# One-hot products for part of the last expert's rows, and last-stage groups of 2 and 4 tiles

**Profiler page.** One profiled execution on the slowest core, in us unless ns is written; L12 is line 12 of the kernel. 1 busy time (PEld: TensorE's weight loads), 2 busy tenths in 40 slices (PEclk: granted clock), 3 DMA queues, 4 the chain that ended last, 5 costly groups with the idle time before them and its releaser, 6 DMA issues.

```text
span 345.8 us, 5679 instructions
## 1 busy us (share of the span) xinstructions
PE 271.2 (78%) x1621; PEld 195.7 (57%) x1621; DVE 223.0 (64%) x792; ACT 172.4 (50%) x511; POOL 153.2 (44%) x161
## 2 busy tenths in 40 slices
PE   2497879999999999740069999999940199999994
PEld 1164546666666667430048888888740146777754
DVE  3989869999898998840045456665522785875233
ACT  3356748777777876430025434334300367656740
POOL 3222131867677686677500555555751632231000
PEclk9879989999999999955569999999985579999999
DMA  7979745333433311011140443233113533111112
GB/s 230 240 190 212 218 137 146 115 113 126 162 128 107 117 40 34 31 50 55 47 117 30 141 129 126 83 120 115 48 38 125 180 97 109 40 30 30 33 30 61
DMA packets 41323, 36.15 MB, mean 105 GB/s; under 512 B 3457, under 2 KB 37010, under 8 KB 41293
## 3 DMA queue, kind: packets, MB, share of 16 engines
q1 hardware_dynamic: 33740, 27.11, 27.5%
q0 software_dynamic: 3328, 6.59, 5.6%
q10 hardware_dynamic: 4224, 2.10, 2.0%
HBM read 20.16 MB, written 15.99 MB: 105 GB/s over the span
## 4 chain that ended last, share of the span: by engine, by line
PE 62%; DVE 13%; issue 8%; DMA 6%; POOL 6%; ACT 2%; SPq 1%; POOLq 0%; DVEq 0%; ACTq 0%
PE ps L1228 9%; PE ps L1240 9%; PE ps L1281 9%; PE ps L1273 9%; PE ps L1073 5%; POOL slots L442 3%; PE ps L1123 3%; PE ps L1206 3%; DMA xs<-slots 2%; PE ps L1067 2%; PE ps L1156 2%; DVE qab L885 2%; PE ps L1082 2%; PE ps L1083 2%; DMA ac<-pairs 1%
## 5 line engine op out<-in xcount | busy, mean ns | idle before, releaser
L442 POOL DMA_INDIRECT slots<-xa,row_u x64 | 64.5, 1007 | 28.4 <-issue 15.1
L492 POOL DMA_INDIRECT pairs<-ys,slot_tok x40 | 41.2, 1031 | 49.0 <-issue 29.7
L615 ACT ACTIVATE hid<-ps,bcol 128x384 f32<-128x384 f32 x64 | 30.4, 525 | 63.9 <-PE ps L1228 63.5
L1240 PEld LDWEIGHTS ps<-w,hid 128*128 128x128 f32 x320 | 39.7, 192 | 2.3 <-issue 1.0
L1240 PE MATMUL ps<-w,hid 128*128 128x128 f32 x320 | 40.0, 275 | 0.7 <-issue 0.7
L1228 PE MATMUL ps<-xeT,w 128*128 128x256 f32 (+1 forms) x128 | 39.9, 441 | 0.4 <-DVE xeT L932 0.4
L1281 PEld LDWEIGHTS ps<-f,hid 128*128 128x128 f32 x256 | 31.0, 192 | 10.4 <-ACT hid L645 6.4
L1273 PE MATMUL ps<-hT,f 128*128 128x512 f32 x64 | 34.2, 640 | 1.5 <-ACT hT L633 1.5
L1281 PE MATMUL ps<-f,hid 128*128 128x128 f32 x256 | 32.9, 278 | 0.8 <-ACT hid L645 0.8
L645 ACT ACTIVATE hid<-ps,vec 128x512 f32<-128x512 f32 x32 | 21.9, 684 | 22.8 <-PE ps L1273 22.8
L918 DVE TENSOR_SCALAR xs<-xs 128x128 f32<-128x128 f32 x40 | 8.7, 294 | 32.9 <-DMA xs<-slots 32.9
(11 more groups left out here) (159 smaller groups left out, 594.5 us busy)
## 6 DMA issues: line engine op xcount, KB each, us to landing
w<-in_w SPq DMA_DIRECT2D x16, 256.0 KB, 4.4
pairs<-res SPq DMA_DIRECT2D x8, 512.0 KB, 4.1
ac<-pairs SPq DMA_DIRECT2D x8, 512.0 KB, 3.9
slots<-empty SPq DMA_DIRECT2D x8, 330.0 KB, 7.5
xs<-slots SPq DMA_DIRECT2D x8, 330.0 KB, 4.1
x<-in_x SPq DMA_DIRECT2D x4, 512.0 KB, 6.7
out<-res ACTq DMA_DIRECT2D x8, 256.0 KB, 2.2
rows<-mod_rows SPq DMA_DIRECT2D x14, 128.0 KB, 3.3
```

The source lines that it names most:

```text
L442: pool.indirect_dma_start(slot_d[:, :], bass.IndirectOffsetOnAxis(row_u[:, t, k:k + 1], 0), xa[:, t, :], None, bounds_check=SLOTS - 1, oob ...
L492: pool.indirect_dma_start(pair_d[:, :], bass.IndirectOffsetOnAxis(slot_tok[q][:, t:t + 1], 0), ys[q][:, t, :], None, bounds_check=TOPK * T ...
L615: act.activation(hid[:, q, k, a:b], ps[:, 2 + 2 * (k % 2) + i, 0:b - a], ACT.Gelu, bias=bcol[:, q, k:k + 1]).then_inc(gelu_ok, 1)
L1240: ins = pe.matmul(ps[:, 6 + i, at:at + P], hid[:, q, k, P * t:P * t + P], w2[:, q, k, :], start=(k == 0), stop=(k == HB - 1))
```

**Old kernel.**

| what | before |
|---|---|
| median of three runs | 347.06 us (346.89 to 348.39) |
| the profiled execution's own time | 347.6 us |
| its span in the trace | 345.8 us |
| mean granted clock of TensorE | 0.906 |
| TensorE matmul busy | 271.2 us, 78% |
| VectorE busy | 223.0 us, 64% |
| ScalarE busy | 172.4 us, 50% |
| GpSimd busy | 153.2 us, 44% |

**Reference program.**

```python
def moe(x, ...):                       # all in float32, 4096 tokens of 128, 8 experts, top 2
    probs = softmax(xf @ router_W + router_b)
    topk_probs, topk_idx = top_k(probs, 2); topk_probs /= topk_probs.sum(-1)
    for eid in range(8):
        idx = first 640 (token, choice) pairs routed to eid      # CAPACITY
        tok, choice = idx // 2, idx % 2
        h = gelu(xf[tok] @ W1[eid] + b1[eid]) @ W2[eid] + b2[eid]
        out = out.at[tok].add(gate[:, None] * h)
...
x = x + ga * block(layernorm(x) * (1 + ca) + sa)       # attention, then moe, each with its residual
h = layernorm(x) * (1 + cb) + sb
x = x + gb * (gelu(h @ w1 + b1) @ w2 + b2)             # FFN, 128 -> 512 -> 128
return x                                               # (16, 256, 128)
```

**Modification.** The last stage has eleven groups, of 2, 2, 2, 2, 4, 4, 4, 4, 4, 2 and 2 token tiles. For the first three of them, six tiles or 768 tokens, the last expert's rows do not go through `pairs`: VectorE compares a row of the 768 token numbers with the token number of each slot and multiplies by the slot's gate, five times 128x768, and TensorE multiplies these matrices with the ungated outputs of the expert, ten products per group. The indirect DMAs of the last expert skip the slots of those tokens, whose indices are moved out of bounds. The loads of the first three groups wait for the scatters of the experts up to the seventh, those of the other groups for all. VectorE adds the choices and the products of the first three groups; GpSimd adds the choices of the others, and it computes the first group's power between the last expert's fourth and fifth scatter. The matrices lie in the memory of `xa`, whose last use is over by then, and the row of token numbers is loaded over a table of the attention.

```diff
+FFN_TILES = (2, 2, 2, 2, 4, 4, 4, 4, 4, 2, 2)
+FFN = tuple((sum(FFN_TILES[:i]), n) for i, n in enumerate(FFN_TILES))
+HEADG = 3
+HEADT = sum(FFN_TILES[:HEADG])
+LAST = EXPERTS - 1
...
+        head_row = konst[:, K_KTAB:K_KTAB + HEADT * P]
+        hot_rows = xa[:, :, :].rearrange("p t c -> p (t c)")[:, 0:ST * HEADT * P].rearrange("p (s n) -> p s n", s=ST)
+
+        def head_ps(g):
+
+            return ps[:, (1, 6, 7)[g], 0:FFN[g][1] * P].rearrange("p (t c) -> p t c", c=C)
+
+        def batches(g):
+
+            t, n = FFN[g]
+            return slice(t // TPB, (t + n) // TPB)
...
+                if e == 1:
+                    sp.wait_ge(qab_ok, BATCH)
+                    sp.dma_start(head_row, head_d.to_broadcast([P, HEADT * P])).then_inc(ld_const, 16)
...
             for q in range(2):
-                sp.wait_ge(added[q], 16 * ST * EXPERTS // 2)
-
-            for g in range(NSUP):
+                sp.wait_ge(added[q], 16 * ST * (EXPERTS - 2) // 2)
+            sp.wait_ge(added_late[0], 16 * ST)
+
+            for g, (t, n) in enumerate(FFN):
                 q = g % 2
-                if g == 2:
-                    sp.wait_ge(first_sum, 1)
-                wait(sp, ysum_ok, g - 2)
-                n = TOPK * SUPT * P
-                sp.dma_start(ac[:, q, :, :, :].rearrange("p t k c -> p t (k c)"),
-                             pair_d[n * g:n * g + n, :].rearrange("(t p k) c -> p t (k c)", p=P, k=TOPK)).then_inc(ld_ac[q], 16)
-
-            sp.wait_ge(st_out, 16 * NSUP)
+                if g == HEADG:
+                    sp.wait_ge(added_late[1], 16 * ST)
+                if g >= 2:
+                    sp.wait_ge(head_step, 2 * min(g - 2, HEADG - 1) + 1)
+                wait(sp, ysum_ok, g - 1 - HEADG)
+                a, b = TOPK * t * P, TOPK * (t + n) * P
+                sp.dma_start(ac[:, q, 0:n, :, :].rearrange("p t k c -> p t (k c)"),
+                             pair_d[a:b, :].rearrange("(t p k) c -> p t (k c)", p=P, k=TOPK)).then_inc(ld_ac[q], 16)
...
+            def add_choices(g):
+
+                q, n = g % 2, FFN[g][1]
+                pool.wait_ge(ld_ac[q], 16 * (g // 2) + 16)
+                wait(pool, ga_step, g - 1)
+                pool.tensor_tensor(ysum[:, q, 0:n, :], ac[:, q, 0:n, 0, :], ac[:, q, 0:n, 1, :], ALU.add).then_inc(ysum_ok, 1)
+
+            def group_scale(g):
+
+                n = FFN[g][1]
+                pool.wait_ge(var2_ok, g + 1)
+                wait(pool, xh2_ok, g - 1)
+                pool.tensor_tensor(rstd2[:, g % 2, 0:n], var2[:, 0:n], power[:, 0:n], ALU.pow).then_inc(rstd2_ok, 1)
...
-                                                bounds_check=TOPK * TOKENS - 1, oob_is_err=False).then_inc(added[q], 16)
-
-            def add_choices(g):
-
-                q = g % 2
-                pool.wait_ge(ld_ac[q], 16 * (g // 2) + 16)
-                wait(pool, ga_step, g - 1)
-                pool.tensor_tensor(ysum[:, q, :, :], ac[:, q, :, 0, :], ac[:, q, :, 1, :], ALU.add).then_inc(ysum_ok, 1)
-
-            for g in range(NSUP):
-                if g + 1 < NSUP:
-                    add_choices(g + 1)
-                pool.wait_ge(var2_ok, g + 1)
-                wait(pool, xh2_ok, g - 1)
-                pool.tensor_tensor(rstd2[:, g % 2, :], var2[:, :], power[:, 0:SUPT], ALU.pow).then_inc(rstd2_ok, 1)
+                                                bounds_check=TOPK * TOKENS - 1, oob_is_err=False)\
+                            .then_inc(added_late[e - LAST + 1] if e >= LAST - 1 else added[q], 16)
+                        if e == LAST and t == ST - 2:
+                            group_scale(0)
+
+            for g in range(1, len(FFN)):
+                if g >= HEADG:
+                    add_choices(g)
+                group_scale(g)
...
+                    if e == LAST:
+                        dve.tensor_scalar(slot_far[:, :], slot_id[:, q, :], TOPK * HEADT * P - 0.5, FAR, ALU.is_lt, ALU.mult).then_inc(last_step, 1)
+                        dve.wait_ge(last_step, ST + 2)
+                        dve.tensor_tensor(slot_tok[q][:, :], slot_id[:, q, :], slot_far[:, :], ALU.add).then_inc(slot_tok_ok, 1)
+                    else:
+                        dve.tensor_copy(slot_tok[q][:, :], slot_id[:, q, :]).then_inc(slot_tok_ok, 1)
...
+            def last_hot_rows():
+
+                dve.wait_ge(slot_gate_ok, EXPERTS)
+                dve.tensor_scalar(last_gate[:, :], slot_gate[:, LAST % 2, :], 0.5, None, ALU.add).then_inc(last_step, 1)
+                dve.wait_ge(last_step, 1)
+                dve.wait_ge(ld_const, 32)
+                dve.wait_ge(x_plus, NSUP)
+                for t in range(ST):
+                    dve.tensor_scalar(hot_rows[:, t, :], head_row, xs[LAST % 2][:, t, ID:ID + 1], last_gate[:, t:t + 1],
+                                      ALU.is_equal, ALU.mult).then_inc(last_step, 1)
+
+            last_hot_rows()
             for i in range(2):
-                gated(EXPERTS - 1, 1, i)
-
-            def group_in(g, q):
-
-                if g == 0:
-                    dve.wait_ge(ld_ac[0], 16)
-                    dve.tensor_tensor(ysum[:, 0, :, :], ac[:, 0, :, 0, :], ac[:, 0, :, 1, :], ALU.add).then_inc(first_sum, 1)
-                    dve.wait_ge(first_sum, 1)
-                    dve.wait_ge(x_plus, NSUP)
-                wait(dve, ysum_ok, g)
-                by_batch = ysum[:, q, :, :].rearrange("p (b t) c -> p b t c", b=2)
-                dve.tensor_tensor(by_batch, by_batch, ga_rows[:, 2 * g:2 * g + 2, :].unsqueeze(2).to_broadcast([P, 2, TPB, C]),
+                gated(LAST, LAST % 2, i)
+
+            def group_sum(g):
+
+                q, n = g % 2, FFN[g][1]
+                dve.wait_ge(ld_ac[q], 16 * (g // 2) + 16)
+                dve.tensor_tensor(ysum[:, q, 0:n, :], ac[:, q, 0:n, 0, :], ac[:, q, 0:n, 1, :], ALU.add).then_inc(head_step, 1)
+                dve.wait_ge(head_step, 2 * g + 1)
+                dve.wait_ge(head_mm, g + 1)
+                dve.tensor_tensor(ysum[:, q, 0:n, :], head_ps(g), ysum[:, q, 0:n, :], ALU.add).then_inc(head_step, 1)
+
+            def group_rows(g):
+
+                q, (first, n) = g % 2, FFN[g]
+                if g < HEADG:
+                    dve.wait_ge(head_step, 2 * g + 2)
+                else:
+                    dve.wait_ge(ysum_ok, g + 1 - HEADG)
+                by_batch = ysum[:, q, 0:n, :].rearrange("p (b t) c -> p b t c", t=TPB)
+                dve.tensor_tensor(by_batch, by_batch, ga_rows[:, batches(g), :].unsqueeze(2).to_broadcast([P, n // TPB, TPB, C]),
                                   ALU.mult).then_inc(ys_gated, 1)
                 dve.wait_ge(ys_gated, g + 1)
-                dve.tensor_tensor(x[:, g * SUPT:(g + 1) * SUPT, :], ysum[:, q, :, :], x[:, g * SUPT:(g + 1) * SUPT, :],
-                                  ALU.add).then_inc(ga_step, 1)
+                dve.tensor_tensor(x[:, first:first + n, :], ysum[:, q, 0:n, :], x[:, first:first + n, :], ALU.add).then_inc(ga_step, 1)
+
+            def group_stats(g):
+
+                q, (first, n) = g % 2, FFN[g]
                 dve.wait_ge(ga_step, g + 1)
-                for t in range(SUPT):
-                    dve.bn_stats(stat2[:, t, :], x[:, g * SUPT + t, :]).then_inc(stat2_ok, 1)
-                dve.wait_ge(stat2_ok, SUPT * (g + 1))
+                for t in range(n):
+                    dve.bn_stats(stat2[:, t, :], x[:, first + t, :]).then_inc(stat2_ok, 1)
+                dve.wait_ge(stat2_ok, first + n)
                 dve.memset(spare[:, 0:1], 0.0)
-                for t in range(SUPT):
+                wait(dve, nmr2_ok, g)
+                for t in range(n):
                     dve.bn_aggr(mv2[:, t, :], stat2[:, t, :]).then_inc(mv2_ok, 1)
-                dve.wait_ge(mv2_ok, SUPT * (g + 1))
+                dve.wait_ge(mv2_ok, first + n)
                 wait(dve, rstd2_ok, g)
-                dve.tensor_scalar(var2[:, :], mv2[:, :, 1], 1e-5, None, ALU.add).then_inc(var2_ok, 1)
-
-                wait(dve, hT_ok, 2 * (g - 1))
-                dve.tensor_scalar(modc[:, q, :, :], modT[:, 2 * g:2 * g + 2, :], 1.0, None, ALU.mult).then_inc(modc_ok, 1)
-
+                dve.tensor_scalar(var2[:, 0:n], mv2[:, 0:n, 1], 1e-5, None, ALU.add).then_inc(var2_ok, 1)
+
+                if g >= 2:
+                    dve.wait_ge(hT_ok, batches(g - 2).stop)
+                dve.tensor_scalar(modc[:, q, 0:n // TPB, :], modT[:, batches(g), :], 1.0, None, ALU.mult).then_inc(modc_ok, 1)
+
+            def group_shift(g):
+
+                q, n = g % 2, FFN[g][1]
                 dve.wait_ge(rstd2_ok, g + 1)
-                dve.scalar_tensor_tensor(out=nmr2[:, q, :], in0=mv2[:, :, 0], scalar=-1.0, in1=rstd2[:, q, :],
+                dve.scalar_tensor_tensor(out=nmr2[:, q, 0:n], in0=mv2[:, 0:n, 0], scalar=-1.0, in1=rstd2[:, q, 0:n],
                                          op0=ALU.mult, op1=ALU.mult).then_inc(nmr2_ok, 1)
 
-            def result(g, q):
-
+            def result(g):
+
```

(152 more changed lines are left out.)

**Forecast.** Bound by a chain on which TensorE idles ahead of the last stage: first up product 12 us earlier, some 3 us given back by clock and drain, some 4.5 us lost, net about 10.5 us; 336.5 us expected, between 332.5 and 341.5.

**Effect.** Change in run time: -3.1%.

The changed kernel takes 336.67 us (335.34 to 337.40), against 347.24 us of the kernel before on the same chip: a ratio of 0.969, 95% interval 0.9656 to 0.9724. The profiled execution took 336.0 us, its span is 334.1 us instead of 345.8 us.

What follows compares the result with a forecast made beforehand.

Steps and rivals of the forecast that it cites:

- a head 12 us shorter: Last expert to last stage: first up product at about 264.3 us instead of 276.14 us, 12 us earlier.
- a stage 1.5 us longer: Last stage: small groups and the fourth group's wait cost some 4.5 us, clock and drain give back some 3 us.
- Early load: Ahead of the last stage: first loads wait only for the expert before, about 253.5 us; 256 KB there at about 257 us.
- The builds on VectorE: Ahead of the last expert's bias: five 128x768 builds, about 1 us each, move the bias from 252.78 to about 253.8 us.
- The products: After the last expert's matmuls: thirty one-hot products at 0.235 us keep TensorE busy; first group's ten end near 257.6 us.
- The clock: Last stage, before at first at half clock: a better clock and the halved drain together give back some 3 us.
- The small groups: Last stage: small groups, together with the fourth group's wait for all scatters, cost some 4.5 us.
- the shorter drain: End of the kernel: a drain of half the size, together with the better clock, gives back some 3 us.
- The fourth group: Last stage: it still waits for all scatters; together with the small groups this costs some 4.5 us.
- The way to a slower kernel: Small groups' fixed costs starve TensorE at head and tail: stage 14 us longer, kernel 349 us; chance of slower 0.03.

**Why the prediction was right in its sum, and which of its sizes missed.**

The main cause is the wait that went away. The changed kernel took 336.67 us instead of 347.24 us; with the first load made to wait again for the last expert's scatters (and the first group's power moved behind the fifth of them), and the one-hot products and the small groups kept, it took 343.04 us, at a ratio of 0.990 instead of 0.969. From the last expert's bias to the last stage's first up product took 23.36 us before and 10.36 us after. These 13.0 us divide into three, each read from one execution of a kernel with parts left out: not waiting gives 7.85 us (18.21 us with the wait put back), the smaller first group 5.38 us (17.98 us with the small groups and neither builds, products nor early load; 1.07 us of it is an operation of VectorE that no longer meets one of GpSimd, see the last section), and the one-hot part takes back 0.23 us (18.21 minus 17.98). With the early load and the old groups of four tiles the kernel took 340.88 us, a ratio of 0.985, and the head was 7.90 us shorter than before, so that the worth of the early load in the head does not hang on the size of the groups.

The forecast was 336.5 us, made of a head 12 us shorter and a stage 1.5 us longer. The steps, one by one:

- Early load. The prediction put it at about 253.5 us and its data at 257 us, and the first up product at 264.3 us. The trace has 254.02, 257.18 and 263.28 us. The prediction also had the power of the first group's normalisation, on GpSimd, behind the last expert's fourth scatter, and that is where the chain now runs: GpSimd is through that scatter at 259.82 us, the variance is there at 259.99 us. Counted from the bias, the first up product was forecast 10.5 us later (264.3 minus 253.8) and came 10.36 us later, so nearly all of the 1.0 us by which the head came out better is the next step's.
- The builds on VectorE. This step failed by its size: from the bias additions, 0.42 us for 256 elements and 0.56 us for 384, the prediction took 1 us for 768 and delayed the bias by 1 us. Five builds took 3.18 us in all, 0.64 us each, and the bias started at 252.92 instead of 252.78 us. The additions of this kernel grow by 0.27 us from 256 to 512 elements (0.42 to 0.69 us), the builds by 0.13 us from 512 to 768 (medians of 0.548 and 0.679 us): an operation of two tensors was the wrong row for one of a single tensor with two scalars per partition. (The builds of 512 elements are those of the kernel with groups of four.) The Trainium skill, "VectorE: DVE Perf Modes", section "What auto-detection actually checks", says that a faster mode is taken when a single source and the destination are in SBUF and their outermost sizes are both even or equal; the slopes agree, 0.51 ns per element for the builds and 1.05 ns for the additions.
- The products. Thirty at 0.235 us were foreseen, 6.97 us were measured, 0.232 us each, all of it in time in which TensorE had been idle.
- The clock. That the products would keep it up was half right. TensorE stood mostly idle from 261.5 to 263.3 us; the granted clock was 1.00 to 264.6 us and then 0.50 to 268.0 us, in the first group: 3.4 us of the stage, against 5.3 us before. With six products instead of thirty it was at 0.50 for 6.3 us of the stage, the stage was 1.01 us longer, and the time, 335.87 us, can't be told from that with all products. But with the small groups alone, without any product, it was at 0.50 for 3.6 us of the stage, and the stage was no longer than in the changed kernel. So beside the early load the products keep the stage from growing by another 1.01 us, by one execution each, and do not make it shorter than it is without the one-hot part. An estimate from these lengths (1.01 us for 2.9 us more at 0.50) makes the 1.9 us less than before worth some 0.7 us, the smaller part of the 3 us that the prediction gave back for the clock and the shorter drain together.
- The small groups. Put at 4.5 us together with the fourth group's wait, and 1.5 us net of what comes back. The stage grew by 2.35 us, to 67.19 us, and by the same amount with the small groups alone. Of this, 1.87 us is idle time of TensorE (3.06 us of the stage instead of 1.19 us), most of it where a new group begins: ahead of the first up product of the third and of the fourth group it waits 0.37 us for ScalarE, which has a GELU of the old group ahead of the modulation of the new one, 0.68 us at the fifth and 0.39 us at the sixth. Before, there was one such wait, 0.40 us at the second group.
- The fourth group. The wait for all scatters that the prediction charged to it cost nothing: GpSimd adds its choices at 266.69 us, and TensorE comes to its up products at 276.18 us, after a wait for ScalarE and not for the load.
- The end. The prediction's sum ends at the last down product and has no term of its own for what follows. There, bias, gain and sum of the last group on VectorE, and its store, are half as large: from the last down product to the end of the span takes 3.6 us instead of 4.8 us.

So the sum came out close in part by luck, because three sizes missed in different directions: the head was 1.0 us better, the stage 0.85 us worse, and the end 1.2 us better than reckoned. By the trace the span fell by 11.7 us, 1.2 us more than the forecast 10.5 us; by the medians the time fell by 10.6 us. That the medians lie so near is luck as well, as the profiled execution before was slower than its median (347.6 against 347.24 us) and the one after faster (336.0 against 336.67 us). The way to a slower kernel that the prediction named, small groups that starve TensorE for 14 us, is the 2.35 us of the stage.

**What to carry to other kernels.**

Where a scatter by indirect DMA and a load behind it stand between two stages, look at which rows of the first loads really depend on the last scatters: carrying those few rows over on chip, by a one-hot product on an idle TensorE, lets the loads start before the last scatters, and it is the wait and not the work that pays. Then look at what the chain meets next: here the early load and GpSimd's scatters reach the first group's power within 0.2 us of each other, so that a still earlier load would bring next to nothing. Make the first group behind such a seam small, since the steps of the chain up to the first matmul shrink with that group, here by 5.1 to 5.4 us; each change of group after it can cost a wait on the engine that serves two groups, here 0.4 to 0.7 us of idle TensorE. Price a new operation from a row with the same kind of operands, not only the same size.

**What the runs showed of the hardware.**

The smallest operation of the chain was slow before for a reason that has nothing to do with its size. In the kernel before, the timeline has, at the first group:

```profile
270.84 1.25 POOL L501 TENSOR_TENSOR ysum<-ac 128x512 f32<-128x512 f32 x1
270.89 1.23 DVE L1017 SCALAR_TENSOR_TENSOR nmr<-mv,rstd 128x4 f32<-128x4 f32 x1 [1.08 <-POOL rstd L508]
```

and after the change:

```profile
261.00 0.16 DVE L1087 SCALAR_TENSOR_TENSOR nmr<-mv,rstd 128x2 f32<-128x2 f32 x1 [0.16 <-POOL rstd L524]
...
276.12 1.36 POOL L517 TENSOR_TENSOR ysum<-ac 128x512 f32<-128x512 f32 x1
...
276.27 1.23 DVE L1087 SCALAR_TENSOR_TENSOR nmr<-mv,rstd 128x4 f32<-128x4 f32 x1
...
303.98 0.16 DVE L1087 SCALAR_TENSOR_TENSOR nmr<-mv,rstd 128x4 f32<-128x4 f32 x1
```

With the same four elements it takes 1.23 us when GpSimd has begun an addition just before, and 0.16 us when it has not. The Trainium skill, "SBUF — State Buffer", section "SBUF: two separate sides", has VectorE and GpSimd share a port pair as an exclusive lock: of a VectorE operation with two inputs in SBUF and a GpSimd operation that reads SBUF, the one to start first holds it for its whole instruction, and the other is blocked; the ends agree with that, 272.12 us for VectorE and 272.09 us for GpSimd, and 277.50 and 277.48 us after the change. In the changed kernel the choices of the first three groups are added on VectorE, and the first group's operation meets no addition of GpSimd: 1.07 us less by these rows, on the chain. With the small groups and no one-hot part the additions lie on VectorE too and the operation takes 0.17 us, so that this part belongs to the 5.38 us of the smaller groups.

An indirect scatter whose rows are partly out of bounds keeps GpSimd as long as a full one: 0.97 to 1.07 us for the first four of the last expert, against 0.97 us before. The fifth took 1.25 us, as did a full one of the expert before it at 248.87 us.
